# The last group of a four-layer graph kernel taken graph by graph, with new orders for all engines

### What is the reference?

```python
# layer 0: attention with 8 heads, adjacency weights, output projection, layer norm
attn = softmax(q k^T / sqrt(32) + log(clip(adj, 1e-8)))
x1 = layer_norm(x + (attn v) Wo^T + bo) * gamma + beta
# layer 1: additive attention
fp = x1 @ fc_w^T + fc_b
logits = leaky(fp q_w + (fp k_w)^T + (1 - adj) * -1e9)
x2 = softmax(logits) @ fp + x1
# layer 2: attention with 8 heads and "soul" terms
scores = Q K^T / sqrt(32) + a_i + c_j + b_g + log(adj + 1e-9)
x3 = softmax(scores) V + x2
# layer 3: as layer 1, with its own weights
out = softmax(leaky(masked logits of x3)) @ (x3 W_fc + b_fc) + x3
```

### Which lines change?

- The last group (number 7) goes through the end of layer 2 and all of layer 3 graph by graph: `use`, `spread`, `scale`, `sum`, the split into high and low parts, `mask`, `leak`, `exp`, `inv`, `turn_p`, `mix` and the store have one step for each graph. The scaling by the reciprocal moves from ScalarE to VectorE there.
- The sums of layer 2 (x3) lie in six buffers in place of two. The four more are those of `x_t`, `x_in` and `x_0`, which are used again once the first layer has left them.
- The load of `L0_gnn_bo`, broadcast over the partitions, is gone. Its column lies with the other columns, and four float32 matmul instructions more spread it in `bias_product`.
- WARMING falls from 17 to 12 identity matmuls, and those of WARM from 21 to 9, in four steps.
- The lists of all five engines, and the banks of many TensorE steps, are new.

```diff
-LATE_RING, SUMS = 8, 3
+LATE_RING, SUMS, LATE_SUMS = 8, 3, 6
...
-SPREAD_BY_PE = ("B", 7)
-WARMING = 17
+LAST = 7
+WARMING = 12
...
-        (7, "den", "B", 0, 5), (4, "mix", "3", 0, 7), (7, "use", "B", 0, 1), (7, "spread", "B", 0, 0),
-        (6, "fc", "3", 0, 3), (5, "turn_p", "3", 0, 1), (6, "fc", "3", 1, 5), (5, "mix", "3", 0, 6),
-        (6, "mask", "3", 0, 0), (7, "fc", "3", 0, 1), (7, "fc", "3", 1, 2), (7, "mask", "3", 0, 7),
-        (6, "turn_p", "3", 0, 0), (7, "turn_p", "3", 0, 1), (6, "mix", "3", 0, 0), (7, "mix", "3", 0, 7),],
+        (7, "use", "B", 0, 1), (7, "use", "B", 1, 0), (4, "turn_p", "3", 0, 2), (7, "spread", "B", 0, 4),
+        (7, "spread", "B", 1, 5), (4, "mix", "3", 0, 2), (6, "fc", "3", 0, 6), (5, "turn_p", "3", 0, 5),
+        (6, "fc", "3", 1, 0), (5, "mix", "3", 0, 6), (6, "mask", "3", 0, 4), (7, "fc", "3", 0, 2),
+        (7, "mask", "3", 0, 1), (7, "fc", "3", 1, 0), (7, "mask", "3", 1, 0), (6, "turn_p", "3", 0, 2),
+        (6, "mix", "3", 0, 2), (7, "turn_p", "3", 0, 5), (7, "turn_p", "3", 1, 6), (7, "mix", "3", 0, 5),
+        (7, "mix", "3", 1, 7),],
...
 WARM = {
-    (0, "q", "0", 0): 1, (2, "mix", "3", 0): 2, (5, "mask", "3", 0): 1, (7, "mask", "3", 0): 2,
-    (6, "turn_p", "3", 0): 8, (7, "turn_p", "3", 0): 7,
+    (3, "turn_p", "3", 0): 2, (5, "mask", "3", 0): 2, (7, "mask", "3", 0): 2,
+    (6, "turn_p", "3", 0): 3,
 }
...
+def by_graph(where, g):
+    return where in ("B", "3") and g == LAST
...
+    def graphs(self, where, n):
+
+        return (n,) if by_graph(where, self.no) else range(GROUP)
...
+        sum_t_3 = [over["sum_t_3"].rearrange("p (o k n) -> p o k n", o=2, k=KT)[:, o, :, :] for o in range(2)]
+        sum_t_3 += [x_t[:, :].rearrange("p (k n) -> p k n", k=KT)]
+        sum_t_3 += [tile.rearrange("p g d -> p (g d)").rearrange("p (k n) -> p k n", k=KT)
+                    for tile in (x_in[:, :, :], x_0[:, 0, :, :], x_0[:, 1, :, :])]
...
-                    sp.wait_ge(out_ready, G.no + 1)
-                    sp.dma_start(out[G.no], x_out[:, G.odd, :]).then_inc(stored[G.odd], 16)
...
+                    sp.wait_ge(out_ready, G.no + 1 + n)
+                    sp.dma_start(of_graphs(out[G.no].rearrange("p (k n) -> p k n", k=KT), "3", G, n),
+                                 of_graphs(x_out[:, G.odd, :, :], "3", G, n)).then_inc(stored[G.odd], 16)
...
-                        G.wait_former(pool, xt_hi_ready["3"], 1, 1)
-                        G.wait_former(pool, x_biased["3"], 1, 1)
-                        G.wait_former(pool, xt_ready["3"], 1, 1)
...
+                        wait_late_sum_free(pool, G)
...
-                                     start=(j == 0), stop=(j == KT - 1))
+                    pe.matmul(to[:, 0:DIM], bv_col[:, j:j + 1].broadcast_to([P, P]), raw["o0"][:, j, :],
+                              start=(j == 0), stop=False, skip_group_check=True)
+                for j in range(KT):
+                    last = pe.matmul(to[:, cols(j)], bo_col[:, j:j + 1].broadcast_to([P, P]), ident[:, :],
+                                     start=False, stop=(j == KT - 1), skip_group_check=True)
```

More of the change, by code:

```diff
@@ L3 @@
 from contextlib import ExitStack
+import itertools
 F32 = mybir.dt.float32
@@ new lines @@
+        (2, "norm", "", 0), (6, "soft", "A", 0), (6, "soft", "A", 1), (0, "turn_p", "1", 0), (6, "soft", "A", 2),
+        (6, "soft", "A", 3), (1, "bias", "1", 0), (1, "fc", "1", 1), (7, "v", "0", 0), (5, "split", "A", 0),
+        (3, "norm", "", 0), (0, "turn_x", "2", 0), (1, "exp", "1", 0), (2, "turn_x", "1", 0), (1, "inv", "1", 0),
[37 rows of a table added]
+    "gpsimd": [
+        (1, "turn_x", "0", 0), (0, "penalty", "", 0), (2, "turn_x", "0", 0), (0, "bias", "0", 0),
+        (0, "split", "A", 0), (3, "turn_x", "0", 0), (1, "bias", "0", 0), (1, "penalty", "", 0), (0, "rstd", "", 0),
+        (4, "turn_x", "0", 0), (1, "split", "A", 0), (2, "penalty", "", 0), (5, "turn_x", "0", 0),
+        (2, "split", "A", 0), (6, "turn_x", "0", 0), (2, "bias", "0", 0), (3, "penalty", "", 0),
+        (4, "penalty", "", 0), (3, "bias", "0", 0), (1, "rstd", "", 0), (3, "split", "A", 0), (7, "turn_x", "0", 0),
+        (4, "bias", "0", 0), (2, "rstd", "", 0), (5, "penalty", "", 0), (4, "split", "A", 0), (3, "rstd", "", 0),
+        (5, "split", "A", 0), (0, "turn_x", "2", 0), (6, "penalty", "", 0), (5, "bias", "0", 0), (4, "rstd", "", 0),
+        (6, "bias", "0", 0), (1, "turn_x", "2", 0), (6, "split", "A", 0), (5, "rstd", "", 0), (2, "turn_x", "2", 0),
+        (0, "sum", "2", 0), (7, "split", "A", 0), (0, "bias", "3", 0), (7, "bias", "0", 0), (0, "turn_x", "3", 0),
+        (6, "rstd", "", 0), (7, "rstd", "", 0), (3, "turn_x", "2", 0), (1, "sum", "2", 0), (7, "penalty", "", 0),
[4 rows of a table added]
@@ L268 @@
         (6, "turn_x", "3", 0), (6, "bias", "3", 0), (7, "bias", "3", 0),],
     "sync": [
-        (0, "load", "x_t", 0), (0, "weight", "q0", 0), (0, "weight", "k0", 0), (0, "load", "cols", 0),
-        (0, "weight", "f1_rows", 0), (0, "load", "adj", 0), (1, "load", "x_t", 0), (0, "weight", "f3", 0),
-        (0, "weight", "f1", 0), (0, "weight", "f3_rows", 0), (0, "load", "out_bias", 0), (1, "load", "adj", 0),
-        (0, "load", "adj_t", 0), (0, "weight", "o0", 0), (0, "weight", "v0", 0), (0, "weight", "k2", 0),
@@ L274 @@
-        (0, "weight", "v2", 0), (1, "load", "adj_t", 0), (0, "load", "x", 0), (2, "load", "adj_t", 0),
-        (2, "load", "x_t", 0), (0, "spread", "A", 0), (3, "load", "adj_t", 0), (3, "load", "x_t", 0),
-        (4, "load", "x_t", 0), (1, "load", "x", 0), (0, "weight", "q2", 0), (1, "spread", "A", 0),
-        (2, "load", "adj", 0), (5, "load", "x_t", 0), (4, "load", "adj_t", 0), (2, "spread", "A", 0),
-        (5, "load", "adj_t", 0), (6, "load", "x_t", 0), (3, "load", "adj", 0), (6, "load", "adj_t", 0),
@@ L279 @@
-        (7, "load", "x_t", 0), (2, "load", "x", 0), (3, "spread", "A", 0), (3, "load", "x", 0),
-        (4, "load", "adj", 0), (4, "load", "x", 0), (4, "spread", "A", 0), (5, "load", "adj", 0),
-        (5, "load", "x", 0), (5, "spread", "A", 0), (7, "load", "adj_t", 0), (6, "spread", "A", 0),
-        (6, "load", "adj", 0), (6, "load", "x", 0), (7, "spread", "A", 0), (7, "load", "adj", 0),
-        (0, "spread", "B", 0), (7, "load", "x", 0), (1, "spread", "B", 0), (2, "spread", "B", 0),
-        (3, "spread", "B", 0), (0, "store", "", 0), (4, "spread", "B", 0), (5, "spread", "B", 0),
@@ L285 @@
-        (1, "store", "", 0), (6, "spread", "B", 0), (2, "store", "", 0), (3, "store", "", 0), (4, "store", "", 0),
-        (5, "store", "", 0), (6, "store", "", 0), (7, "store", "", 0),],
+        (0, "load", "x_t", 0), (0, "weight", "q0", 0), (0, "load", "cols", 0), (0, "weight", "k0", 0),
+        (0, "weight", "f3", 0), (0, "weight", "f1_rows", 0), (1, "load", "x_t", 0), (0, "weight", "f1", 0),
+        (0, "weight", "v0", 0), (0, "load", "adj_t", 0), (0, "load", "adj", 0), (0, "weight", "v2", 0),
@@ new lines @@
+        (0, "weight", "o0", 0), (1, "load", "adj_t", 0), (2, "load", "adj_t", 0), (0, "weight", "f3_rows", 0),
+        (3, "load", "adj_t", 0), (0, "weight", "q2", 0), (4, "load", "adj_t", 0), (2, "load", "x_t", 0),
+        (0, "load", "x", 0), (0, "spread", "A", 0), (3, "load", "x_t", 0), (4, "load", "x_t", 0),
+        (5, "load", "adj_t", 0), (1, "load", "x", 0), (1, "load", "adj", 0), (2, "load", "adj", 0),
+        (1, "spread", "A", 0), (0, "weight", "k2", 0), (5, "load", "x_t", 0), (6, "load", "adj_t", 0),
@@ new lines @@
+        (2, "load", "x", 0), (2, "spread", "A", 0), (6, "load", "x_t", 0), (3, "load", "adj", 0),
+        (3, "spread", "A", 0), (7, "load", "x_t", 0), (3, "load", "x", 0), (4, "load", "adj", 0),
+        (5, "load", "adj", 0), (7, "load", "adj_t", 0), (4, "load", "x", 0), (4, "spread", "A", 0),
+        (5, "spread", "A", 0), (6, "load", "adj", 0), (6, "spread", "A", 0), (5, "load", "x", 0),
+        (7, "load", "adj", 0), (6, "load", "x", 0), (7, "spread", "A", 0), (7, "load", "x", 0),
+        (0, "spread", "B", 0), (1, "spread", "B", 0), (2, "spread", "B", 0), (0, "store", "", 0),
@@ L287 @@
+        (3, "spread", "B", 0), (4, "spread", "B", 0), (1, "store", "", 0), (5, "spread", "B", 0),
+        (6, "spread", "B", 0), (2, "store", "", 0), (3, "store", "", 0), (4, "store", "", 0), (5, "store", "", 0),
+        (6, "store", "", 0), (7, "store", "", 0), (7, "store", "", 1),],
 }
 WARM = {
-    (0, "q", "0", 0): 1, (2, "mix", "3", 0): 2, (5, "mask", "3", 0): 1, (7, "mask", "3", 0): 2,
-    (6, "turn_p", "3", 0): 8, (7, "turn_p", "3", 0): 7,
+    (3, "turn_p", "3", 0): 2, (5, "mask", "3", 0): 2, (7, "mask", "3", 0): 2,
@@ L322, in last_reader @@
     return {"turn_shift": lambda: (f"shift_ready_{where}", g + 1),
-            "use": lambda: ("kept", 1) if (where, g) == SPREAD_BY_PE else (f"ot_ready_{where}", g + 1),
+            "use": lambda: ("kept", n + 1) if by_graph(where, g) else (f"ot_ready_{where}", g + 1),
             "den": lambda: (f"inverted_{where}", g + 1),
```

(182 more changed lines are left out.)

108 lines of the change are left out of this document (39 added, 69 removed), and 388 rows, old and new, of the table ORDER.

### What did one profiled run look like?

One profiled execution on the slowest core, in us unless ns is written; L12 is line 12 of the kernel. 1 busy time (PEld: TensorE's weight loads), 2 busy tenths in 40 slices (PEclk: granted clock), 3 DMA queues, 4 the chain that ended last, 5 costly groups with the idle time before them and its releaser, 6 DMA issues.

```text
span 242.1 us, 8659 instructions; the slowest of 8 cores (236.4 to 242.1 us)
## 1 busy us (share of the span) xinstructions
PE 231.1 (95%) x3416; PEld 211.6 (87%) x3416; DVE 183.5 (76%) x402; ACT 164.9 (68%) x441; POOL 85.6 (35%) x110
## 2 busy tenths in 40 slices
PE   7999999999999996999999999999999999989994
PEld 7999988998898886899999999999898989878893
DVE  2169679778798885978789699678896877798762
ACT  4437455587583793688678998998949385947761
POOL 5220551361681262234414552703422434053510
PEclk9999999999999999799999999999999999999999
DMA  5882412244422112101201101001020101103112
GB/s 150 254 250 90 108 45 93 51 108 131 130 71 77 34 46 68 44 27 46 68 1 43 49 4 43 3 3 43 4 89 4 43 3 45 47 3 131 47 43 89
DMA packets 16312, 15.92 MB, mean 66 GB/s; under 512 B 1936, under 2 KB 11792, under 8 KB 16272
## 3 DMA queue, kind: packets, MB, share of 16 engines
q1 hardware_dynamic: 16272, 15.36, 21.7%
HBM read 9.33 MB, written 2.10 MB: 47 GB/s over the span
## 4 chain that ended last, share of the span: by engine, by line
PE 79%; DVE 6%; DMA 4%; SPq 4%; issue 2%; ACT 2%; POOL 1%; DVEq 0%; ACTq 0%; POOLq 0%
PE banks L1155 14%; PE banks L1157 12%; PE banks L1156 12%; PE banks L1289 6%; PE banks L1245 6%; PE banks L1218 6%; PE banks L1273 5%; PE banks L1377 5%; SPq L619 4%; DMA inv_wide_A<-inv_A 3%; PE banks L1386 3%; PE banks L1300 2%; PE banks L1365 2%; PE banks L1255 1%; PE banks L1371 1%
## 5 line engine op out<-in xcount | busy, mean ns | idle before, releaser
L768 ACT ACTIVATE banks<-banks 128x512 f32<-128x512 f32 x64 | 34.5, 586 | 9.8 <-PE banks L1255 9.8
L1066 DVE SCALAR_TENSOR_TENSOR weights_B<-adj_t,banks 128x512 f32<-128x512 f32 x32 | 20.4, 680 | 5.5 <-ACT banks L768 5.5
L1066 DVE SCALAR_TENSOR_TENSOR weights_A<-adj_t,banks 128x512 f32<-128x512 f32 x32 | 20.6, 677 | 3.0 <-ACT banks L768 2.1
L1038 DVE TENSOR_REDUCE shift_cols_A<-banks 128x4 f32<-128x512 f32 x32 | 20.4, 679 | 3.0 <-PE banks L1218 3.0
L1038 DVE TENSOR_REDUCE banks<-banks 128x4 f32<-128x512 f32 x32 | 20.3, 685 | 1.9 <-PE banks L1230 1.8
L1155 PE MATMUL banks<-w_hi_f,xt_hi 128*128 128x258 f32 x64 | 19.8, 310 | 0.6 <-DVE w_lo_f L949 0.4
L1155 PE MATMUL banks<-w_hi_v,xt_hi 128*128 128x256 f32 (+1 forms) x64 | 19.5, 305 | 0.0
L689 POOL TENSOR_TENSOR xt_lo<-x_t,xt_hi 128x512 fp32r<-128x512 f32 x7 | 9.1, 1303 | 28.6 <-ACT xt_hi L797 28.6
L1155 PE MATMUL banks<-xt_hi,w_hi_q 128*128 128x256 f32 x64 | 18.6, 290 | 0.0
L1155 PE MATMUL banks<-xt_hi,w_hi_k 128*128 128x256 f32 x64 | 18.5, 289 | 0.0
L1156 PE MATMUL banks<-w_hi_v,xt_lo 128*128 128x256 f32 (+1 forms) x64 | 18.4, 287 | 0.0
(11 more groups left out here) (189 smaller groups left out, 758.6 us busy)
## 6 DMA issues: line engine op xcount, KB each, us to landing
scratch<-weights_dram SPq DMA_DIRECT2D x11, 256.0 KB, 5.5
x_t<-x_t_dram SPq DMA_DIRECT2D x8, 256.0 KB, 3.5
x_in<-x_dram SPq DMA_DIRECT2D x8, 256.0 KB, 2.9
inv_wide_A<-inv_A SPq DMA_DIRECT2D x32, 64.0 KB, 1.9
out_dram<-scratch SPq DMA_DIRECT2D x8, 256.0 KB, 2.1
inv_wide_B<-inv_B SPq DMA_DIRECT2D x28, 64.0 KB, 1.9
adj<-adj_dram SPq DMA_DIRECT2D x8, 128.0 KB, 3.0
adj_t<-adj_t_dram SPq DMA_DIRECT2D x8, 128.0 KB, 3.8
```

The source lines that it names most:

```text
L768: act.activation(bank[TURNED_BANKS[n]][:, :], bank[TURNED_BANKS[n]][:, :], ACT.Exp, scale=-1.0).then_inc(exped[where], 1)
L1038: dve.tensor_reduce(to, bank[NATURAL_BANKS[n]].rearrange("p (u m) -> p u m", u=UNITS), axis=AX.X, op=ALU.min).then_inc(maxed[where], 1)
L1066: dve.scalar_tensor_tensor(weights[where][:, n, :].rearrange(units, h=2), adj_t[:, G.late, :].unsqueeze(1).broadcast_to([P, 2, GROUP * P]) ...
```

### What were the times without the change?

| | |
|---|---|
| median of the runs | 243.7 us (242.6 lowest) |
| profiled execution's own time | 243.86 us |
| span of its slowest core | 242.1 us (cores 236.4 to 242.1) |
| PE busy | 231.1 us (95%) |
| DVE busy | 183.5 us (76%) |
| ACT busy | 164.9 us (68%) |
| POOL busy | 85.6 us (35%) |
| chain that ended last | PE 79%, DVE 6%, DMA 4%, SPq 4% |

### What was predicted before the run?

TensorE was taken to bound nearly the whole run, latency the two ends. The terms 1.0 - 0.4 + 2.3 + 1.1 = 4.0 us gave 239.7 us from 243.7, between 237.2 and 242.5.

### What happened to the run time?

Run time went down by 1.3%.

The changed kernel takes 240.58 us (median of 7 runs, 239.14 to 241.04) where the kernel before takes 243.7 us. The ratio is 0.9873, with a 95% interval of 0.9844 to 0.9901: 3.1 us, or 1.3%, faster. Every ratio in this document is taken against the runs of the kernel before that were made beside it (243.7 us here, 243.17 and 243.52 us beside the experiments), so differences between kernels go by ratios and not by plain times.

What follows compares the result with a forecast made beforehand.

Steps and rivals of the forecast that it cites:

- The end: Behind the last projection: graph-by-graph work leaves one graph's work, and group 6's mixes go ahead; counted as 2.3 us.
- on paper: At the end: halved mask, scaling, residual and other steps plus fewer last matmul instructions, 3.0 us before the cut to 2.3.
- a little: At the end: unsized allowance for the half store, within the count of 2.3 us.
- The start: Before the first products: ten identity instructions fewer, 1.8 us at their mean, counted as 1.0 us because weights and columns limit.
- the output bias: At the start: four instructions that spread the output bias cost 0.4 us back.
- The middle: Long middle stretch: six buffers and new orders win from 3.6 us of idle TensorE; counted as 1.1 us.
- The rival: Start and tail: lower granted clock, plus a new wait in the middle, eats the gain; about 244.5 us, no own chance.

### Why was the prediction right, and which terms were off?

The prediction was 239.7 us, between 237.2 and 242.5 us; 240.58 us was measured. The largest single piece of the 3.1 us, and so the main cause as far as pieces were put back one by one, is the new end of the kernel, with the shorter start second. With the old end put back (group 7 whole, the old order of its and group 6's last steps) the changed kernel takes 242.07 us and its ratio to the kernel before rises from 0.9873 to 0.9946: 1.8 us. With the six identity matmuls put back at the start it rises to 0.9912: 0.95 us.

This is what the pieces are worth among the new lists. Stage by stage against the kernel before it looks different. From layer 2's first exponentials to the end the median core takes 120.8 us in the kernel before, 120.4 us in the changed one and 122.3 us in the changed one with the old end. The new end so makes good 1.5 us that the new lists lose in that stretch, and 0.4 us are left over. The net gains lie ahead of it: 0.5 us up to the first exponentials and 1.3 us in layer 0.

- **The end, counted as 2.3 us: 1.8 us among the new lists.** The mechanism was right: one graph's mask, scaling and residual behind the last projection take 5.84 us in place of 7.48 us. But that is 1.6 us, where the prediction had 3.0 us "on paper", and of it 0.8 us are lost ahead of the last eviction and 0.4 us behind the last residual. The first graph's mask now stands ahead of the last projection, with two identity matmuls, and moves that projection back: its eviction begins 14.29 us behind group 7's first exponentials in layer 2, where it was 13.48 us. The second graph's scaling runs only 0.39 us behind the first's, so that both transposes go in one pair and the first graph wins little. Half the work does not take half the time either: on core 0 the last leak went from 0.42 to 0.28 us and the last mask from 0.61 to 0.35 us. And the last store took 2.87 us behind the last residual where one whole store took 2.51 us; the prediction allowed "a little" for it. So from group 7's first exponentials in layer 2 to the end the kernel gained 0.5 us over the one before (23.48 to 23.00 us). What the prediction didn't see is on the other side: a mask that waited 0.63 us directly behind its own projection has other work ahead of it now.
- **The start, 1.0 us less 0.4 us for the output bias: about right.** The identity matmuls cost 0.7 to 1.1 us by stages and 0.95 us by time. The reasoning of 0.18 us for each of ten instructions gave 1.8 us, which was rightly cut, but for a reason that isn't the whole one. 0.18 us is a mean of a slow and a fast part: on core 0 of the kernel before the instructions follow each other at 0.21 us until about 6.5 us and at 0.11 us from then on, and the ones left out are the last. Twelve are gone and not ten, and still the first product starts only 1.1 us earlier as the median of the cores (6.63 against 7.72 us). The shorter start is paid in part with slow products, on core 0 until about 7.7 us. By the Trainium skill, "TensorE: Matmul & The Clock Gate", section "What's actually happening", the gated clock is the default and activity releases it; the trace agrees, with 0.21 us an instruction at first and 0.11 us later. The four instructions for the output bias take 0.45 us of the chain (19.81 to 20.26 us on core 0 of the changed kernel); no run takes them out alone.
- **The middle, counted as 1.1 us: about 0.8 us, and from another place.** The prediction set it against 3.6 us of idle TensorE without naming a wait that would go, so that the size came near is luck; 2.2 of the 3.6 us were the single wait for a late spread told below, which the slowest core had. It is what is left: 3.1 - 1.8 - 0.95 + 0.45 us. The six buffers give nothing: with two the kernel takes 239.85 us, against 240.58 us. Layer 0 wins 1.3 us as the median of the cores (85.07 to 83.81 us). Before, group 7's scores waited 0.6 to 2.2 us on five of eight cores for a bank, whose reader waited for a spread that landed late, and on the worst core half a clock followed. Moving one step of the kernel before, so that this spread is issued 1.3 us earlier relative to its use, took the wait away on all cores and made it 0.75 us faster (ratio 0.9969, 0.9941 to 0.9996). The changed order also leaves more time there (88.14 to 93.71 us, 5.57 us against 4.92 us), and none of its cores waits. But it adds waits of its own that the kernel before had not. The timeline of core 0 after shows both, one where the transposed scores of group 4 in layer 2 need the bank of a `use` placed just ahead, and one where group 7's scores need the bank of a transpose placed directly ahead of them, until ScalarE has emptied it:

```profile
180.13 1.12 PE L1304 MATMUL banks<-qt_B,kt_B 32*128 32x128 f32 x29 [1.11 <-DVE inv_wide_B L1131]
```

```profile
207.98 0.84 PE L1277 MATMUL banks<-kt_B,qt_B 32*128 32x128 f32 x20 [0.76 <-issue]
```

  They take 0.6 to 1.3 us and 0.75 to 0.9 us on every core. They go with what the new lists lose in layer 2, which takes as long as before (97.40 us against 97.35 us) although the mask's wait in it is gone. No run moves the steps in question, so that this is read from the trace and not shown by an experiment.
- **The rival, a lower clock with fewer identity matmuls, came at the start only.** The first products ran at half pace there, but the start still gained. In the end it didn't come: the granted clock of the slowest core was 1.00 in the last 8.7 us too, and on no core did it fall ahead of TensorE's last mix. That half the clock can follow a long wait was seen with a misplaced step: it made TensorE wait 2.3 us on all eight cores, three of them then ran at half the clock, and the kernel took 244.21 us.

Three things stay open. The sizes by ratio have intervals of about 0.3% each (0.7 us). Only the 1.8 us stand clear of them; the 0.95 us of the start rest on the stage lengths (by plain medians, 240.79 against 240.58 us, it would be 0.2 us), and the 0.8 us of the middle are a remainder. The stage lengths of the two profiled executions add up to 2.2 us at the median core, and the 0.9 us between that and 3.1 us are not placed; the slowest core of the kernel before had 3.4 us at half the clock, which no core of the changed one had in its middle. And in the changed kernel a load of x lands late on some cores (102.86 us after an issue at 98.33 us, on another core 98.31 after 95.64 us); issued 5 us or more earlier, it changed the ratio from 0.9873 to 0.9883, which is no difference.

### What carries over to other kernels?

Cut the last piece of work finely only as far as the pieces really follow each other: here halves that ran 0.4 us apart, one more small store and a mask ahead of the last projection left 0.5 us over the kernel before of the 3.0 us on paper. An old piece put back into a new order tells what the new piece is worth there (1.8 us here), not what it gained over the old kernel; look at the stage lengths for both. Before a count of instructions is priced at their mean, see whether all of them ran at one pace. A step that gives back a bank through another engine or a transfer wants other TensorE steps between it and the next user of the bank, on the scale of that round trip: moving one step by 1.3 us took away waits of up to 2.2 us. When an order is cut from two lists for an experiment, compare from a boundary ahead of every step that moved, since a boundary in between showed 0.2 us where 1.9 us were lost.

### What was not expected of the hardware?

- The pace of TensorE's first instructions doubles (0.21 to 0.11 us an identity instruction) anywhere from 4.4 to 7.8 us, at another time on each core and in each execution, although all cores begin the same row at 1.53 us. In the changed kernel four of eight cores reach it only behind the start of their first product.
- A wait of 2.2 to 2.3 us in TensorE was followed by half the clock on some cores only: on three of eight in one execution, where all had waited equally long, and on the one core that waited 2.21 us in the kernel before. The shorter waits, up to 1.4 us, were not followed by it there. Where it came it cost 1.5 us more (17.25 us against 15.73 us for the same stage).
- A spread of 64 KB lands 1.9 us behind its issue as the median, but one took 4.50 us on core 6 of the kernel before (from 91.81 us; it was scaled with at 96.41 us). No run here shows why single ones take over twice as long.
- Two stores of half a group end 2.87 us behind the last residual, one store of the whole 2.51 us, on nearly all cores of all traces.
